# Empty expert tiles that scatter to spare rows by their place in the pair

## The diff under test

The spare rows grow from 128 to 384. The padding of a partly filled tile keeps the first 128, an empty tile in slot 0 takes the second 128 and one in slot 1 the third. The list gets a second column for empty tiles, and the map gives an empty tile one or the other by its place in the pair. The count in `wait_of` no longer includes the tile just ahead for an empty tile. All spare rows are still set to zero at the start of the kernel, in the output and in the table that is gathered from.

```diff
-ROWS = T + P
+SPARE = 3 * P
+ROWS = T + SPARE
...
-    t[:, C_PAD] = T + p
+    t[:, C_PAD:C_PAD + 3] = T + p[:, None] + np.array([0, P, 2 * P])
+    t[:, C_EMPTY] = PADCOL + p % 2
...
-        listed = sb("listed", [P, PADCOL + 1, 2], I32)
+        listed = sb("listed", [P, PADCOL + 2, 2], I32)
...
-            chain(dve.tensor_tensor(t_new[:, :], t_new[:, :], t_end[:, :], ALU.max))
             dve.scalar_tensor_tensor(out=t_map[:, 1:2], in0=t_new[:, :], scalar=16.0,
                                      in1=cst[:, C_LANDED:C_LANDED + 1], op0=ALU.mult, op1=ALU.add)
...
-            dve.tensor_scalar(t_map[:, 2:3], t_map[:, 2:3], float(PADCOL), None, ALU.min).then_inc(map_made, 1)
+            dve.tensor_scalar(t_map[:, 2:3], t_map[:, 2:3], cst[:, C_EMPTY:C_EMPTY + 1], None, ALU.min).then_inc(map_made, 1)
...
                 pool.wait_ge(spare_ready, 1)
+                half = SPARE // 4
                 for s in range(2):
-                    rows = slice(64 * s, 64 * s + 64)
-                    pool.dma_start(out[T + 64 * s:T + 64 * s + 64, :], zrow[rows, :]).then_inc(y_added[s], 16)
-                pool.dma_start(xn2_rows[T:ROWS, :], zrow[:, :]).then_inc(spare_st, 16)
+                    first = T + 2 * half * s
+                    pool.dma_start(out[first:first + 2 * half, :].rearrange("(p k) d -> p k d", k=2),
+                                   zrow[0:half, :].unsqueeze(1).to_broadcast([half, 2, D])).then_inc(y_added[s], 16)
+                pool.dma_start(xn2_rows[T:ROWS, :].rearrange("(p k) d -> p k d", k=3),
+                               zrow[:, :].unsqueeze(1).to_broadcast([P, 3, D])).then_inc(spare_st, 16)
...
-            pool.tensor_copy(listed[:, PADCOL, :], prefill[:, 0, :]).then_inc(spare_ready, 1)
+            pool.memset(listed[:, PADCOL:PADCOL + 2, 1], 0).then_inc(spare_ready, 1)
+            pool.tensor_copy(listed[:, PADCOL:PADCOL + 2, 0], cst[:, C_PAD + 1:C_PAD + 3]).then_inc(spare_ready, 1)
             pool.wait_ge(list_in, 16)
-            pool.wait_ge(spare_ready, 4)
+            pool.wait_ge(spare_ready, 5)
```

More of the change, by code:

```diff
@@ L59 @@
 PADCOL = E * SLOTS
-C_ID, C_COS, C_SIN, C_KPOS, C_TOK, C_IOTA8, C_PAD, C_TILE, C_LANDED, C_END = (int(n) for n in np.cumsum(
-    [0, P, R, R, L + LOOKBACK, 4, 8, 1, 1, 1]))
+C_ID, C_COS, C_SIN, C_KPOS, C_TOK, C_IOTA8, C_PAD, C_TILE, C_LANDED, C_EMPTY, C_END = (int(n) for n in np.cumsum(
+    [0, P, R, R, L + LOOKBACK, 4, 8, 3, 1, 1, 1]))
 assert AHEAD <= P
@@ L1778, in scaled @@
             def scaled(n, k):
-                cols = [dve.value_load(col_of[0:1, bass.ds(n * 2 + (s - 2), 1)], min_val=0, max_val=PADCOL)
+                cols = [dve.value_load(col_of[0:1, bass.ds(n * 2 + (s - 2), 1)], min_val=0, max_val=PADCOL + 1)
                         for s in range(2)]
@@ L1914, in pick @@
                 wait(pool, xt_full[s], turned)
-                col = pool.value_load(col_of[0:1, bass.ds(t, 1)], min_val=0, max_val=PADCOL)
+                col = pool.value_load(col_of[0:1, bass.ds(t, 1)], min_val=0, max_val=PADCOL + 1)
                 pool.tensor_copy(idg[s][k][:, :], listed[:, bass.ds(col, 1), 0]).then_inc(idg_ready, 1)
@@ L1940, in add @@
                     wait(pool, y_added[s], n * 16 - 16)
-                    col = pool.value_load(col_of[0:1, bass.ds(n * 2 + (s - 2), 1)], min_val=0, max_val=PADCOL)
+                    col = pool.value_load(col_of[0:1, bass.ds(n * 2 + (s - 2), 1)], min_val=0, max_val=PADCOL + 1)
                     pool.tensor_copy(ids[s][k][:, :], listed[:, bass.ds(col, 1), 0]).then_inc(ids_ready[s], 1)
```

## The computation

```python
def _L0_ffn_ref(x, w_gate, wi_0, wi_1, wo):
    E, K, M = (8, 2, 256)
    xf = x.reshape(-1, d)                                   # 4096 tokens of 512
    top_logits, top_idx = jax.lax.top_k(jnp.dot(xf, w_gate), K)
    weights = jax.nn.softmax(top_logits, axis=-1)
    ...
    sorted_x = jnp.take(xf, token_ids, axis=0)              # tokens sorted by expert
    h0 = jax.lax.ragged_dot(sorted_x, wi_0, group_sizes)
    h1 = jax.lax.ragged_dot(sorted_x, wi_1, group_sizes)
    inter = jax.nn.silu(h0) * h1
    out_sorted = jax.lax.ragged_dot(inter, wo, group_sizes)
    ...
    out = jnp.einsum('tkd,tk->td', out, weights)

x = x + _L0_xattn_ref(_layernorm(x, axis=-1), ctx_2048, itok_BxS_0_1023, ...)
x = x + _L0_ffn_ref(_layernorm(x, axis=-1), ...)
```

## Where the time went without the edit

| what | value |
|---|---|
| median of three runs | 1631.79 us (1630.93 to 1633.92) |
| the profiled execution's own time | 1629.5 us |
| its span | 1627.7 us |
| TensorE busy | 1564.3 us (96%) |
| VectorE busy | 1158.3 us (71%) |
| ScalarE busy | 752.9 us (46%) |
| GpSimd busy | 503.8 us (31%) |
| mean granted clock of TensorE, share of full speed | 0.989 |
| the chain that ended last: PE, DMA, DVE, issue | 87%, 3%, 3%, 3% |
| in that chain, `rows_out<-ysb,ids` | 2% |

### Its profile

How to read it: one execution, slowest core, us unless ns; L and a number is a source line. 1 busy time by engine, 2 the same in 40 slices (tenths; PEclk the granted TensorE clock), 3 DMA queues, 4 the chain that set the end, 5 groups by cost and what they waited for, 6 DMA issues and landing times.

```text
span 1627.7 us, 32816 instructions
## 1 busy us (share of the span) xinstructions
PE 1564.3 (96%) x9689; PEld 1356.6 (83%) x9690; DVE 1158.3 (71%) x2413; ACT 752.9 (46%) x2001; POOL 503.8 (31%) x656
## 2 busy tenths in 40 slices
PE   8999999999999999999999999999987999899994
PEld 5889898898989898898989898898964878788883
DVE  7867777776877777776877777776764856566663
ACT  4645353544535353535535353535443544444442
POOL 2212112121212112121212111221203767676664
PEclk9999999999999999999999999999999999999997
DMA  9011111011111111011111111010306755666665
GB/s 325 34 50 55 39 39 52 32 45 45 33 45 58 39 39 52 32 45 42 36 45 58 38 40 52 32 45 26 103 27 209 167 103 103 103 106 118 105 103 78
DMA packets 71466, 113.73 MB, mean 70 GB/s; under 512 B 8336, under 2 KB 34192, under 8 KB 71440
## 3 DMA queue, kind: packets, MB, share of 16 engines
q0 software_dynamic: 18928, 39.66, 13.8%
q1 hardware_dynamic: 52512, 73.75, 13.4%
HBM read 76.89 MB, written 36.50 MB: 70 GB/s over the span
## 4 chain that ended last, share of the span: by engine, by line
PE 87%; DMA 3%; DVE 3%; issue 3%; ACT 2%; POOL 1%; POOLq 1%; DVEq 0%; SPq 0%; ACTq 0%
PE bank L633 24%; PE bank L634 23%; PE bank L635 23%; PE bank L767 4%; DMA rows_out<-ysb,ids 2%; PE bank L976 2%; PE bank L811 2%; PE bank L698 1%; PE bank L697 1%; PE bank L686 1%; PE bank L677 1%; PE bank L676 1%; PE bank L802 1%; PE bank L1009 1%; DMA xg<-xn_rows,idg 1%
## 5 line engine op out<-in xcount | busy, mean ns | idle before, releaser
L1046 ACT ACTIVATE tT_hi<-bank 128x512 fp32r<-128x512 f32 x256 | 152.6, 596 | 227.9 <-PE bank L767 166.9
L1062 ACT ACTIVATE probs<-probs,negmax 128x128 f32<-128x128 f32 x512 | 199.0, 391 | 96.2 <-DVE negmax L1327 94.7
L1859 POOL TENSOR_TENSOR rotc<-rotc,rots 128x256 f32<-128x256 f32 x64 | 47.2, 737 | 577.7 <-DVE rots L1372 577.7
L1287 DVE TENSOR_TENSOR tT_lo<-bank,tT_hi 128x512 fp32r<-128x512 f32 x256 | 173.8, 686 | 48.9 <-ACT tT_hi L1046 46.6
L633 PE MATMUL bank<-Bo_hi,tT_hi 128*128 128x512 f32 x512 | 204.8, 400 | 0.2 <-DVE tT_lo L1287 0.2
L634 PE MATMUL bank<-Bo_lo,tT_hi 128*128 128x512 f32 x512 | 202.3, 395 | 0.0
L635 PE MATMUL bank<-Bo_hi,tT_lo 128*128 128x512 f32 x512 | 201.9, 394 | 0.0
L1951 POOL DMA_INDIRECT rows_out<-ysb,ids x72 | 126.1, 1751 | 82.2 <-DVE ysb L1787 27.6
L634 PE MATMUL bank<-kvT_lo,q_abs 128*128 128x128 f32 x512 | 141.4, 276 | 0.0
L635 PE MATMUL bank<-kvT_hi,q_abs 128*128 128x128 f32 x512 | 140.6, 275 | 0.0
L1322 DVE SCALAR_TENSOR_TENSOR probs<-bank,rstd,outside 128x512 f32<-128x512 f32 x128 | 95.6, 747 | 50.5 <-PE bank L635 50.5
(11 more groups left out here) (247 smaller groups left out, 4471.6 us busy)
## 6 DMA issues: line engine op xcount, KB each, us to landing
xn<-x_t SPq DMA_DIRECT2D x16, 512.0 KB, 3.5
xin<-x SPq DMA_DIRECT2D x16, 512.0 KB, 4.2
x<-x SPq DMA_DIRECT2D x32, 256.0 KB, 2.7
rows_out<-x SPq DMA_DIRECT2D x32, 256.0 KB, 2.0
xn_rows<-xn SPq DMA_DIRECT2D x32, 256.0 KB, 2.0
wi<-L_ffn_wi SPq DMA_DIRECT2D x16, 512.0 KB, 4.7
xn<-ctx SPq DMA_DIRECT2D x15, 512.0 KB, 3.5
up_r<-W_up SPq DMA_DIRECT2D x4, 1024.0 KB, 13.9
```

Source lines behind the costliest of these rows:

```text
L1046: act.activation(dst, o[:, n0:n1], ACT.Copy).then_inc(hi_done, 1)
L1062: ins = act.activation(probs[:, h, :], probs[:, h, :], ACT.Exp, bias=negmax[:, h:h + 1], accum_out=rowsum[:, h:h + 1])
L1287: ins = dve.tensor_tensor(dst, o[p0:p1, n0:n1], hi_part.bitcast(F32), ALU.subtract)
L1859: pool.tensor_tensor(c_[:, :, 0:h], c_[:, :, 0:h], s_[:, :, h:R], ALU.subtract).then_inc(rot_done, 1)
```

## On the chip

About level: a run takes 0.22% less time than it did.

| | before | changed |
|---|---|---|
| median, 20 runs each | 1631.64 us (1629.77 to 1638.02) | 1628.99 us (1624.32 to 1634.37) |
| ratio, 95% interval | | 0.9978 (0.9969 to 0.9988) |
| the profiled execution's own time, its span | 1629.5 us, 1627.7 us | 1624.32 us, 1622.5 us |
| from the issue of tile 68's scatter to the end | 25.68 us | 17.03 us |
| ScalarE takes up x_t | 10.31 us | 14.23 us |

The change makes the kernel 2.65 us faster, where 8.8 were forecast; 1628.99 us lies above the forecast range. The profiled execution of the changed kernel is the fastest of its 20, so its span is not the median's; what follows reads sections of the traces, not spans. The last row is not the change's alone: a second profile of the kernel before has its first scatter at 1268.42 us.

A forecast was written before the change was run, and what follows sets the result against it. TensorE was taken to set the pace over the whole span, but the change to act in the chain of waits of the last four scatters. 1631.8 - 9.5 (wait) + 0.7 (zeros) = 1623.0 us, range 1619.5 to 1627.0.

The forecast's parts named there:

- the empty tiles' wait: Last scatters: tiles 69, 70 and 71 no longer wait for the tile ahead; last issue and end move by minus 9.5 us.
- a chain of landings: Scatters of tiles 68 to 71: each issued about 0.9 us after the one ahead landed, each landing taking 4.86 to 4.98 us.
- the rival that doubled the landing: Tail: two scatters in flight double the landing, no gain, and zeros cost their full 2.6 us: 1634.4 us; no separate chance given.
- tiles 70 and 71 wait for landings: Tail: tile 70 waits for tile 68, issued 1607.8 us; tile 71 for tile 69 and tile 70's issue, 1609.9 us.
- most of it should hide behind the engines' work on the first group; I charge 0.7 us: Kernel start: most of the 2.6 us transfer of about 1.05 MB of added zeros is hidden, leaving plus 0.7 us.
- the transfer time of the added bytes (2.6 us): Kernel start: 0.52 MB of zeros took 3.2% of 40 us, so the added 1.05 MB takes twice that.

## Review

### Why the prediction was wrong: the tail paid, and the zeros cost several times the 0.7 us allowed for them

**The main cause.** The change saves about 8 us behind the last matmuls and gives most of it back through its extra zeros at the start. These 1.05 MB are among the zeros that GpSimd issues at 2.4 to 4.7 us, at the same time as SyncE issues x_t, the turned first group of tokens. ScalarE sat idle 6.98 us for x_t in the changed kernel (3.26 us before), and VectorE and TensorE then waited 2.1 and 3.8 us behind it (0 and 1.7 us before). With the same zeros held back until x_t had landed, and nothing else changed, the kernel took 1624.91 us, 9.1 us under the kernel before beside it (6.7 to 12.1), where the change as it was made stood 2.4 to 2.65 us under it.

**What was right: the empty tiles' wait.** The prediction read the last four scatters as a chain of landings, and took tiles 69 to 71 for empty ones. It expected 7.9 instead of 17.35 us from the first to the last of the four issues. Measured were 8.7 and 9.3 us in two profiles of the changed kernel, and 8.1 us where the two extra sets of zeros were issued only at about 47 us. The tail, from the first of the four issues to the end, shrank from 25.68 to 17.03 us in the first two profiles, 8.65 instead of 9.5, and from 25.04 to 18.16 us in the second two. By time, putting only the wait back cost 8.2 us (1639.04 against 1630.80 us). Scatters in flight together were not slowed to a degree that matters: the last ten landed in 4.9 us in the median, the three before the change that ran alone in 4.86 to 4.98 us, so the rival that doubled the landing did not come about.

**What was a little off in the tail.** The prediction let tiles 70 and 71 wait for landings. In the changed kernel's first profile they waited for VectorE's `ysb`: TensorE's last matmuls stood 0.43 us apart instead of 0.23, at a mean granted clock of 0.62 from 1608 to 1612 us, after it had waited 3.3 us for VectorE's `wo_lo`, the low part of the weights that VectorE splits. In its second profile tile 70 did wait for a landing, 7.4 us behind the first of the four issues, and tile 71 followed its issue. So the last issue came 8.7 and 9.3 us behind the first of the four, not 7.9.

**The step that failed: "most of it should hide behind the engines' work on the first group; I charge 0.7 us".** This term was mis-sized: 0.7 us had no row behind it, and by time the zeros cost 1.9 to 5.9 us. The sum took the transfer time of the added bytes (2.6 us) from a view over 40 us, and did not ask which of the loads there an engine waits for. One there is: already in the kernel before, ScalarE sat idle 3.26 us for x_t, and the first rotary work follows from it. In the first comparison's profiles both came 3.9 us later, in a second profile of each kernel 0.9 and 1.8 us. Of the rotary work's 3.9 us, TensorE's later start makes 2.3, and 1.6 came from TensorE's granted clock, which fell to 0.50 behind the longer idle time. Not all of it is the zeros': from 5 to 7 us, when nearly no zeros moved yet in either kernel, the loads already moved 0.38 MB instead of 0.57. With the extra zeros early x_t was taken up at 12.56 to 14.23 us in four profiles, without them at 10.31 to 12.16 us in six, and at 10.77 us with all zeros held back; the first gather of the expert stage, at about 1,237 us, still came 1.1 to 3.7 us later in the four than in the six. By time the kernel with the early zeros and with the wait put back took 5.9 us (3.9 to 8.2) more than the kernel before, and of two kernels cut to their first 8 pairs of tiles the one with the early zeros took 1.9 us more.

**The sum as measured.** The wait -8.2 us, the zeros +5.9 us: -2.3 us, beside -2.65 us in the first comparison. Both terms are differences to the same kernel with the wait put back, so they must add up to the -2.4 us of the change on that chip, and that sum shows nothing new. What bears on them from outside is the kernel with the zeros held back: it keeps the tail and stands at -9.1 us (-12.1 to -6.7), where the wait alone gives -8.2.

**What stays open.** The traces show 1.1 to 3.7 us of the zeros' cost, at the first gather. Where the rest up to 5.9 us lies, and whether it is real, is not settled, and the profile of the kernel with the zeros held back does not tell: it is of the slowest of its four executions, and its first gather comes only 0.9 to 1.9 us earlier than with the zeros early. 4 us for the zeros and 7.5 for the wait would fit the intervals of all the full kernels as well. Single executions differ by up to 10 us, in part by TensorE's granted clock in the first pair (0.50 or 1.00 from 1255 to 1260 us in two executions of the kernel before, 4.7 us apart at the first scatter) and by stalls of 3.1 us at boundaries between experts that one execution of a kernel has and another has not.

**A trap on the way.** Issuing the two extra sets of zeros only at about 47 us, behind the first group's statistics, made the kernel 12.0 us faster than the kernel before, which looks as if the zeros cost 9.7 us. Some 4 us of that are another thing: the same kernel with the wait put back was still 4.3 us faster than the kernel before, and cut to its first 8 pairs of tiles it was 4.1 us faster than the kernel before cut likewise. In these three kernels GpSimd sat idle 0.84 us ahead of one gather of the second pair and 0.88 to 0.90 ahead of the next scatter, where in the changed kernel it sat idle 1.18 and 0.90 and in the kernel before 0.83 and 1.21. The scatter then came just ahead of VectorE's split of the weights instead of just behind it, the two issues took 2.2 to 2.5 us less together, and TensorE's step over the first boundary between experts took 9.6 to 10.3 us instead of 14.8 to 16.0. Why GpSimd's idle time was shorter was not tried; the instruction streams differ by the two late stores and a wait.

### What to carry to other kernels

Setup stores that nobody needs for a thousand microseconds can cost time when they share the DMA engines with the first load that the engines wait for. Find that load in the waits of the first stretch, not in the average over the stretch, and issue such stores behind it: here one wait on its semaphore turned a gain of 2.4 to 2.65 us into one of 9.1 (6.7 to 12.1). And where a variant gains more than the section it touches can give, time it once more with the gain undone before the surplus is put down to the same cause.

### What the runs showed of the hardware that was not expected

- An indirect scatter's issue on GpSimd took 1.62 us where it began 0.14 us ahead of two VectorE subtractions (two SBUF inputs each, 2.36 us together), and 2.52 us where it began 0.20 us behind them; the next issue took 2.01 against 3.34 us. The Trainium skill, page "SBUF — State Buffer", section "SBUF: two separate sides", says that GpSimd and VectorE share one pair of ports, for which a VectorE instruction with two SBUF inputs contends with a GpSimd one that reads SBUF, that whichever starts first holds it for its whole instruction, and that the other one waits. The longer issues behind VectorE agree; VectorE's subtractions took 2.36 us in either order, so no run here shows VectorE waiting.
- A shift of about 0.3 us on GpSimd, which is busy 31% of the span, goes with some 4 us of the whole kernel in the three kernels with late zeros: there the gathers come before TensorE needs them at the first boundary. No run moved this shift alone.
- TensorE's granted clock fell to 0.50, its lower level of 1.2 GHz, from 19 to 21 us in the first profile of the changed kernel, behind 3.8 us in which it had nothing to do (13.95 to 17.74 us); before, with a gap of 1.7 us at the same place, it stayed at 1.00. The matmuls from there to the next group took 4.45 instead of 2.90 us.
